# A macaron FFN–attention–FFN block: the second FFN's weighted product kept in PSUM with three "up" banks, one gate product moved earlier, and a new order in the middle

**Profile.** One profiled execution on the slowest core, in us unless ns is written; L12 is line 12 of the kernel. 1 busy time (PEld: TensorE's weight loads), 2 busy tenths in 40 slices (PEclk: granted clock), 3 DMA queues, 4 the chain that ended last, 5 costly groups with the idle time before them and its releaser, 6 DMA issues.

```text
span 1588.9 us, 48489 instructions
## 1 busy us (share of the span) xinstructions
PE 1520.2 (96%) x19224; PEld 996.8 (63%) x19224; DVE 1437.3 (90%) x2912; ACT 1254.2 (79%) x1764; POOL 1318.8 (83%) x924
## 2 busy tenths in 40 slices
PE   4999869999999999999999999999999999987998
PEld 3777535666666666666666666666666666654555
DVE  6657789999999999999999999999999998967897
ACT  4443577888888888888888888888888888885654
POOL 2566548999999999999999999999999997764666
PEclk9999999999999999999999999999999999999999
DMA  7333130212111121212121211111221212003443
GB/s 203 115 116 118 34 80 12 57 46 53 41 43 42 42 51 43 51 32 52 32 52 45 58 42 42 42 42 46 48 52 32 52 32 52 21 2 101 129 135 120
DMA packets 65727, 95.68 MB, mean 60 GB/s; under 512 B 11744, under 2 KB 24544, under 8 KB 65248
## 3 DMA queue, kind: packets, MB, share of 16 engines
q1 hardware_dynamic: 62416, 91.66, 21.9%
q10 hardware_dynamic: 3088, 0.92, 0.3%
HBM read 39.72 MB, written 2.36 MB: 26 GB/s over the span
## 4 chain that ended last, share of the span: by engine, by line
PE 83%; DVE 6%; issue 4%; POOL 3%; ACT 2%; DMA 1%; ACTq 0%; POOLq 0%; DVEq 0%
PE ps L1020 14%; PE ps L994 14%; PE ps L1021 14%; PE ps L1040 8%; PE ps L1042 8%; PE ps L1038 8%; PE ps L523 3%; PE ps L1009 3%; PE ps L1002 2%; PE ps L501 2%; POOL area L681 2%; PE ps L503 2%; PE ps L502 2%; PE ps L988 2%; PE ps L987 2%
## 5 line engine op out<-in xcount | busy, mean ns | idle before, releaser
L1384 POOL TENSOR_TENSOR area<-area 128x1024 f16<-128x1024 f32 (+1 forms) x512 | 833.5, 1647 | 81.7 <-ACT area L1301 72.6
L1172 DVE TENSOR_REDUCE area<-ps 128x1 f32<-128x512 f32 x1024 | 664.9, 684 | 11.2 <-PE ps L994 8.7
L1299 ACT ACTIVATE area<-ps 128x1024 f16<-128x1024 f32 x512 | 525.5, 1026 | 142.5 <-PE ps L1021 142.3
L1040 PE MATMUL ps<-cv_all,area 128*128 128x64 f16 x4096 | 457.3, 195 | 0.0
L1038 PE MATMUL ps<-cv_all,area 128*128 128x65 f16 x4096 | 455.5, 193 | 0.6 <-POOL area L1384 0.5
L1042 PE MATMUL ps<-cv_all,area 128*128 128x65 f16 x4096 | 454.2, 192 | 0.0
L1040 PEld LDWEIGHTS ps<-cv_all,area 128*128 128x128 f16 x4096 | 381.9, 97 | 78.9 <-issue 0.3
L1038 PEld LDWEIGHTS ps<-cv_all,area 128*128 128x128 f16 x4096 | 384.5, 97 | 60.1 <-issue 9.0
L994 PE MATMUL ps<-area 128*128 128x512 f16 x1024 | 388.5, 380 | 4.8 <-DVE area L1172 4.8
L1020 PE MATMUL ps<-area 128*128 128x512 f16 x1024 | 389.2, 380 | 3.6 <-DVE cv_all L1213 1.1
L1021 PE MATMUL ps<-area 128*128 128x512 f16 x1024 | 389.3, 380 | 0.0
(11 more groups left out here) (173 smaller groups left out, 2265.5 us busy)
## 6 DMA issues: line engine op xcount, KB each, us to landing
area<-area SPq DMA_DIRECT2D x384, 128.0 KB, 2.7
area<-f_w_rows_in_dram SPq DMA_DIRECT2D x126, 256.0 KB, 3.3
xg<-in_x SPq DMA_DIRECT2D x4, 512.0 KB, 9.3
out_x<-xg SPq DMA_DIRECT2D x3, 512.0 KB, 5.0
area<-in_wup SPq DMA_DIRECT2D x1, 1024.0 KB, 9.1
cs<-in_rope SPq DMA_DIRECT2D x1, 1024.0 KB, 9.9
area<-area SPq DMA_DIRECT2D x64, 2.0 KB
area<-in_wg SPq DMA_DIRECT2D x1, 512.0 KB, 7.9
```

Source lines behind the costliest of these rows:

```text
L1040: nc.tensor.matmul(o[:, 0:DH], p_hi[:, s % 4, c:c + P], latents[:, DH + 1:CV], start=False, stop=False, skip_group_check=True)
L1172: nc.vector.tensor_reduce(mx[:, hd, kh, qt:qt + 1], bank, AX.X, ALU.max).then_inc(s_mr, 1)
L1299: nc.scalar.activation(p_hi[:, s % 4, :], sc, ACT.Exp, scale=0.125).then_inc(s_e16, 1)
L1384: nc.gpsimd.tensor_tensor(p_lo[:, s % 4, c0:], src[:, (s // 2) % 2, :], p_hi[:, s % 4, c0:], ALU.subtract).then_inc(s_pp, 1)
```

**Timings so far.**

| what | value |
|---|---|
| median of 3 runs | 1592.28 us |
| profiled execution, its own time | 1590.73 us |
| its span | 1588.9 us |
| TensorE busy | 1520.2 us (96%) |
| VectorE busy | 1437.3 us (90%) |
| ScalarE busy | 1254.2 us (79%) |
| GpSimd busy | 1318.8 us (83%) |
| mean granted TensorE clock | 0.992 |

**Reference program.**

```python
def ffn(x):                                   # E = 8 experts, inner width 128
    weights = routing_weights(x, Wr, temperature)
    gate = einsum('btd,edi->beti', x, Wg)
    up   = einsum('btd,edi->beti', x, Wu)
    h    = silu(gate) * up
    e_out = einsum('beti,eid->betd', h, Wd)
    return einsum('bte,betd->btd', weights, e_out)

x = x + 0.5 * ffn(layernorm(x))
x = x + attention(layernorm(x))               # 16 heads of 64, rotary embedding, residual inside
x = x + 0.5 * ffn(layernorm(x))
```

**Change tried.** In the second FFN the weighted product is written over the up product in its PSUM bank, and both halves are made from there; the up banks are three (2, 3, 4). VectorE makes each low half one step later than its product and ahead of the next; GpSimd makes none. Steps 1, 5, 7 and 9 of the first three turns and the last two steps keep `hw` as float32 in SBUF and use the float32 down product. Some small routing temporaries move to SBUF, and the second norm's scratch to bank 5. In the first FFN, the second gate/up product is issued ahead of the transposition of the first weight rows, and the rest of the second norm runs after the first `hw`. The orders at the start of attention change.

```diff
-            hw = carve(2 * 512).rearrange("p (s n) -> p s n", s=2)
+            HW = 2 if name == "f1" else 3
+            hw = carve(HW * 512).rearrange("p (s n) -> p s n", s=HW)
...
+            WHOLE = (1, 5, 7, 9)
+            def in_fp32(i):
+                return first or i >= 16 * B - 2 or i < 16 * (B - 1) and i % 16 in WHOLE
+            def up_bank(i):
+                return 2 + i % (2 if first else 3)
...  # TensorE, gate_up: what the up bank waits for
-                            pe.wait_ge(read, i - 1)
+                        if bank < 2 or first:
+                            if i >= 2:
+                                pe.wait_ge(read, i - 1)
+                        elif i >= 3 and in_fp32(i - 3):
+                            pe.wait_ge(s_hw, i - 2)
+                        elif i >= 3:
+                            pe.wait_ge(s_hl, halves_up_to(i - 3))
...  # TensorE, down
-                        if first:
-                            last = nc.tensor.matmul(o, hw[:, b, tokens], wd32[:, e, :], ...
+                        if in_fp32(i):
+                            last = nc.tensor.matmul(o, hw[:, i % HW, tokens], wd32[:, e, :], ...
...  # TensorE, start of the first FFN
-   lambda: gate_up(0, 0, 0), lambda: pe.wait_ge(s_wcr, 1), lambda: weight_rows(0), lambda: row_on_all(0), lambda: gate_up(1, 0, 1),
+   lambda: gate_up(0, 0, 0), lambda: gate_up(1, 0, 1), lambda: pe.wait_ge(s_wcr, 1), lambda: weight_rows(0), lambda: row_on_all(0),
...  # ScalarE
-                        if not first:
+                        if not in_fp32(i):
-                            nc.scalar.copy(hw_hi[:, i % 3, :], hw[:, k % 2, :]).then_inc(s_hh, 1)
+                            nc.scalar.copy(hw_hi[:, i % 3, :], ps[:, up_bank(i), :]).then_inc(s_hh, 1)
...  # GpSimd
-                        if not first and i > 0 and low_by_pool(i - 1):
-                            nc.gpsimd.tensor_tensor(hw_lo[:, (i - 1) % 3, :], hw[:, 1 - k % 2, :], hw_hi[:, (i - 1) % 3, :],
-                                                    ALU.subtract).then_inc(s_hlp, 1)
...  # VectorE
-                    nc.vector.tensor_tensor(hw_lo[:, i % 3, :], hw[:, i % 2, :], hw_hi[:, i % 3, :], ALU.subtract).then_inc(s_hl, 1)
+                    nc.vector.tensor_tensor(hw_lo[:, i % 3, :], ps[:, up_bank(i), :], hw_hi[:, i % 3, :], ALU.subtract).then_inc(s_hl, 1)
...
+                        if not first and i > 0 and not in_fp32(i - 1):
+                            low_half(i - 1)
                         v.wait_ge(s_gw, i + 1)
                         v.wait_ge(s_u, i + 1)
-                        nc.vector.tensor_tensor(hw[:, b, :], gw[:, b, :], ps[:, 2 + b, :], ALU.mult).then_inc(s_hw, 1)
-                        if not first and i > 0 and not low_by_pool(i - 1):
-                            low_half(i - 1)
+                        h = hw[:, i % HW, :] if in_fp32(i) else ps[:, up_bank(i), :]
+                        nc.vector.tensor_tensor(h, gw[:, b, :], ps[:, up_bank(i), :], ALU.mult).then_inc(s_hw, 1)
+                        if first and i == 0:
+                            for f in second_norm:
+                                f()
...  # orders at the start of attention
-        pe_start = "trrlrrrrtrtrltrrrlrtlataaablaaaaaaaabtalralababmbbbrbSbb"
-        dve_start = "lrrlrrrrrrlNrNrNrNlraaalabaaaaaaaablalraababmbbblrbbb"
-        act_start = "nfnnhfhncxfcfnchfxxcnhfnxhnxxhfxcxfhhc"
-        pool_start = "ssoossssooossooossssoooos"
+        pe_start = "trrtlrrrtrrlrrtlrrtrlaaaatalaaabbtabaaalbalabaabmrrSbbbb"
+        dve_start = "lrrlrrrrrlNrNrNNrlrraaalaaaaabbabalaaalbaabaabmlrrbbbb"
+        act_start = "nfnnhfhncfxfnnhchxfccxnhfncfxhxcfxhxxh"
+        pool_start = "ssssoosoosssoooossoossoos"
```

More of the change, by code:

```diff
@@ L361, in temporaries @@
             def temporaries(p):
-                bank, small = (6, ps[:, 7, 256:256 + 3 * TB]) if p == 0 and not first else (5, ps[:, 4, 8 * GT:8 * GT + 3 * TB])
+                bank, small = (5, ps[:, 4, 8 * GT:8 * GT + 3 * TB]) if first else (6, ps[:, 7, 256:256 + 3 * TB]) if p == 0 else (5, r678)
                 parts = ps[:, bank, :].rearrange("p (c n) -> p c n", n=TB * E)
@@ L367, in ffn @@
             silu_warm = carve(1)
+            r678 = carve(3 * TB)
             t01 = carve(2 * TB * E).rearrange("p (a n) -> p a n", a=2)
@@ L386, in ffn @@
             lag = 0 if first else 2
[L387 to L394, removed]
             s_y = sem(name + "_y_added")
@@ L400, in ffn, with halves_up_to @@
             row_bank = (5, 7)
+            def in_fp32(i):
+                return first or i >= 16 * B - 2 or i < 16 * (B - 1) and i % 16 in WHOLE
+            def halves_up_to(i):
+                return sum(not in_fp32(n) for n in range(i + 1))
+            def up_bank(i):
+                return 2 + i % (2 if first else 3)
             def transposed(p, a):
@@ L459, in transpose @@
                         pe.wait_ge(s_wt, p)
+                        if p == 2:
+                            pe.wait_ge(s_rstd, 2)
                     for j in range(4):
@@ L495, in gate_up @@
                     cols = bass.ds(t * S + 512 * (k // E), 512)
-                    for w_h, w_l, bank, read, done in ((g_hi, g_lo, 0, s_si, s_g), (u_hi, u_lo, 2, s_hw, s_u)):
-                        if not (t == 0 and k < 2):
-                            pe.wait_ge(read, i - 1)
-                        o = ps[:, bank + b, :]
+                    for w_h, w_l, bank, read, done in ((g_hi, g_lo, b, s_si, s_g), (u_hi, u_lo, up_bank(i), s_hw, s_u)):
+                        if bank < 2 or first:
[5 more added lines that the diff above has]
+                            pe.wait_ge(s_hl, halves_up_to(i - 3))
+                        elif i == 2:
+                            pe.wait_ge(s_cx, 4 * B * PAIRS + 1)
+                        o = ps[:, bank, :]
                         nc.tensor.matmul(o, w_h[:, e, :], xt_hi[:, cols], start=True, stop=False)
@@ L518, in down @@
                         pe.wait_ge(s_wdl, 2)
-                        pe.wait_ge(*low_ready(i))
+                        pe.wait_ge(s_hl, halves_up_to(i))
                     for j in range(4):
                         o, tokens = ps[:, 6 + k // E, P * j:P * j + P], slice(P * j, P * j + P)
-                        if first:
-                            last = nc.tensor.matmul(o, hw[:, b, tokens], wd32[:, e, :], start=(e == 0 and j == 0), stop=(e == E - 1),
+                        if in_fp32(i):
+                            last = nc.tensor.matmul(o, hw[:, i % HW, tokens], wd32[:, e, :], start=(e == 0 and j == 0), stop=(e == E - 1),
                                                     skip_group_check=True)
@@ L575, in tensor @@
                              lambda: weights_ready(1), lambda: router(0), product, lambda: weights_ready(3), lambda: gate_up(0, 0, 0),
-                             lambda: pe.wait_ge(s_wcr, 1), lambda: weight_rows(0), lambda: row_on_all(0), lambda: gate_up(1, 0, 1),
+                             lambda: gate_up(1, 0, 1), lambda: pe.wait_ge(s_wcr, 1), lambda: weight_rows(0), lambda: row_on_all(0),
                              banks_ready, lambda: row_on_all(1)]
@@ L630, in turn @@
                             silu(i + 1, *((t, k + 1) if k < 15 else (t + 1, 0)))
-                        if not first:
+                        if not in_fp32(i):
                             act.wait_ge(s_hw, i + 1)
-                            if i > 0:
+                            if i >= 1:
                                 act.wait_ge(s_dn, i)
-                            nc.scalar.copy(hw_hi[:, i % 3, :], hw[:, k % 2, :]).then_inc(s_hh, 1)
+                            nc.scalar.copy(hw_hi[:, i % 3, :], ps[:, up_bank(i), :]).then_inc(s_hh, 1)
                         if first and k == 9:
@@ L640, in turn @@
                         if not last:
-                            if first and k in (0, 1):
-                                normed(t + 1, k)
+                            if first and k in ((1, 2) if t == 0 else (0, 1)):
+                                normed(t + 1, k - 1 if t == 0 else k)
                             if not first and t < B - 2 and k in (8, 8 + 1):
@@ L682, in turn @@
                                                 ALU.mult).then_inc(s_gw, 1)
-                        if not first and i > 0 and low_by_pool(i - 1):
-                            pool.wait_ge(s_hh, i)
-                            if i > 1:
-                                pool.wait_ge(s_dn, i - 1)
-                            nc.gpsimd.tensor_tensor(hw_lo[:, (i - 1) % 3, :], hw[:, 1 - k % 2, :], hw_hi[:, (i - 1) % 3, :],
-                                                    ALU.subtract).then_inc(s_hlp, 1)
                         if first and k == 11:
@@ L773, in low_half @@
                 def low_half(i):
-                    v.wait_ge(s_hh, i + 1)
-                    if i > 0:
+                    v.wait_ge(s_hh, halves_up_to(i))
+                    if i >= 1:
                         v.wait_ge(s_dn, i)
```

(35 more changed lines are left out.)

**Predicted.** TensorE was expected to set the pace in the second FFN. Gains of 5 us there, 1.5 at the first FFN's start and 0.5 in the middle sum to 7 us, from 1592.3 to 1585.3 us, range 1579 to 1590.

**Outcome.** The kernel now needs 0.88% less time.

The kernel after took 1577.41 us (median of 4 runs, 1576.23 to 1577.91), against 1591.37 for the kernel before over all its runs up to then: ratio 0.9912, 95% interval 0.9897 to 0.9928. That is 14.0 us faster, twice what was forecast and outside the range on its fast side. The profiled executions differ by 12.8 us of span, 1588.9 against 1576.1.

The account below looks back on a forecast made before the run.

Parts of the forecast that it names:

- the term for the orders: Middle, start of attention: the new order removes no work; counted as 0.5 us gained, uncertain by 3 us either way.
- the term for the second FFN: Second FFN: of TensorE's 12 us idle, 9 recovered and 4 paid back, 5 us net, shorter tail included.
- The prediction's mechanism: Second FFN, VectorE: 50 low halves with a PSUM operand take 0.68 us, not 1.12, relieving VectorE by about 24 us.
- The view that TensorE would set the pace in every turn: Second FFN: with VectorE relieved by about 24 us and a third up bank, TensorE should set the pace.
- The price of the 14 float32 down products: Second FFN, TensorE: each takes about 0.9 to 1.05 us against about 0.67 in float16, 3 to 5 us more.
- 4 of 9 recovered microseconds: Second FFN: 9 of TensorE's 12 idle us recovered, 4 paid back for float32 down products, 5 us net.
- The start of the first FFN: First FFN: a 2.4 us gate/up product leaves the place between the weight rows' copies; counted as 1.5 us gained.
- GpSimd's first multiplication: Start of first FFN: still waits for its DMA until 35.50, so the gain counts 1.5 us, not 2.4.
- The way to a slower kernel: Second FFN: VectorE's serial 2.1 us loop exceeds TensorE's 2.0, about 1596 us; slower by over 0.2% had chance 0.08.

**Why the prediction was wrong in size.**

The kernel became 14.0 us faster by the medians (1591.4 to 1577.4 us), where 7 were forecast. By the two profiled executions, 12.8 us apart, 5.4 us came from the second FFN, 5.2 from the new orders at the start of attention, and 2.2 from the start of the first FFN; the other 1.2 us are what these two executions differ from the medians. The main cause of the miss is the term for the orders, 4.7 us too small; the term for the second FFN was 2 us too small at equal clock.

**The orders in the middle: 0.5 us forecast, 5.2 measured. This is the step that failed.** The prediction said that the new order removes no work and counted 0.5 us. With the four order strings alone, in the old kernel, the stretch from the first FFN's last weighted product to attention's first score product took 60.4 us instead of 65.5, as in the changed kernel (60.3). An order removes no work, but it decides which engine stands still in its own queue. Before, ScalarE's queue read, from the timeline:

```profile
191.56 0.78 ACT L1340 ACTIVATE area<-ps,lnsb 128x512 f32<-128x512 f32 x1
194.73 1.05 ACT L1317 CAST area<-area 128x1024 f16<-128x1024 f32 x1 [2.39 <-POOL area L1391]
195.68 0.77 ACT L1340 ACTIVATE area<-ps,lnsb 128x512 f32<-128x512 f32 x1
196.35 1.64 ACT L1326 ACTIVATE area<-xg,minus_mean_both,rstd_both 128x128 f32<-128x128 f32 x4
197.89 1.03 ACT L1317 CAST area<-area 128x1024 f16<-128x1024 f32 x1
198.83 0.58 ACT L1347 CAST xt_hi<-ps 128x512 f16<-128x512 f32 x1
```

It waited 2.39 us for GpSimd's rotation sum (L1391), only to cast a rotated chunk (L1317). The copies of transposed activations (L1340), the next rows (L1326) and the casts of the latents (L1347) stood behind it, and VectorE's norm behind those. After the change:

```profile
189.86 0.76 ACT L1355 ACTIVATE area<-ps,lnsb 128x512 f32<-128x512 f32 x1
190.52 3.18 ACT L1341 ACTIVATE area<-xg,minus_mean_both,rstd_both 128x128 f32<-128x128 f32 x8
193.60 0.56 ACT L1362 CAST xt_hi<-ps 128x512 f16<-128x512 f32 x1
194.07 0.58 ACT L1362 CAST xt_lo<-ps 128x512 f16<-128x512 f32 x1
194.55 0.37 ACT L1365 CAST cv_all<-ps 128x256 f16<-128x256 f32 x1
194.81 1.05 ACT L1332 CAST area<-area 128x1024 f16<-128x1024 f32 x1
```

The latents' casts come before the rotation's, with no wait. Moving two of these casts behind the latents in the old kernel, and nothing else, gave 2.1 us at the end of the norm and 1.6 us at the first score. Putting two rotation products and two maxima behind the last latents, and nothing else, gave 1.2 us: that work falls into attention's first unit, where VectorE had 3.1 us idle before and 1.2 after. Of each of the two gains 1.0 us was left where the second FFN begins, and all 5.2 of the whole change were. The two add up to 2.8 of the 5.2 us at the first score; the rest belongs to the other parts of the new orders (a transposition and the latents earlier on TensorE, one rotation fewer inside the norm) or to the parts acting together, and was not taken apart. The trace of before showed the 2.39 us wait, and the prediction gave it no term: it did not follow which later work stood behind the waiting cast.

**The second FFN: 5 us forecast, 5.4 measured, and 7.0 with the second FFN changed alone.** The 5.4 us include a loss of 1.7 to the lower clock in the first turn, so 7.0 is the fair figure, and 5 was too small. The stage by turns, in us, each run cut at the same instructions; tail is the stretch from the second last product to the end:

| kernel | turns 1 / 2 / 3 | turn 4 / tail | stage |
|---|---|---|---|
| before | 39.1 / 36.8 / 36.1 | 27.9 / 8.6 | 148.5 |
| changed (clock 0.96 in turn 1) | 38.5 / 35.4 / 35.1 | 27.7 / 6.5 | 143.1 |
| only the second FFN changed | 36.8 / 35.4 / 35.1 | 27.7 / 6.5 | 141.5 |
| changed, product back in SBUF (clock 0.96 in turn 1) | 39.7 / 37.6 / 38.5 | 27.6 / 6.6 | 150.1 |
| changed, no float32 steps in turns 1 to 3 | 38.1 / 37.0 / 35.9 | 27.5 / 6.5 | 145.0 |

The prediction's mechanism, a low half slowed by its second SBUF input, was right, but it is one part of three. VectorE's low half had both inputs in SBUF and took 1.12 us; with one in PSUM it takes 0.69. With the product put back in SBUF and all else as changed, the stage took 7.0 us more, and the kernel 1585.1 us instead of 1577.4. In that run a low half that began just behind a GpSimd product of 1.26 us took 1.75 us, and the low halves that were slowed in this way add up to the growth of each turn. By the Trainium skill (SBUF — State Buffer, "Who interferes with whom") a VectorE instruction with two SBUF inputs contends with a GpSimd instruction that reads SBUF, as its second input comes through the shared read interface, while one with at most one SBUF input, outside the modes that use both ports, does not. The trace agrees: 1.75 us against 0.69 for the low half beside GpSimd, and at most 0.69 for all 50 of them once one input was in PSUM. Six of those 50 ran beside a GpSimd product for their whole length and took 0.68 us, as this one from the changed kernel's timeline:

```profile
1477.91 1.27 POOL L693 TENSOR_TENSOR area<-area 128x512 f32<-128x512 f32 x1 [1.32 <-ACT area L634]
1477.92 0.68 DVE L783 TENSOR_TENSOR area<-ps,area 128x512 f16<-128x512 f32 x1
```

The second part is the float32 steps. The view that TensorE would set the pace in every turn was wrong in the first three: without their float32 steps TensorE had less to do, but the kernel was 2.3 us slower by the medians and the stage 3.5 us longer at equal clock, as VectorE had 12 more low halves, each behind a cast, and TensorE waited 10.3 us for low halves instead of 4.8. Those three turns then took 111.0 us together, only 1.0 less than before, and 107.2 with the float32 steps at full clock. With the float32 steps but the product in SBUF they took 115.8, or about 114 if the lower clock cost the same 1.7 as in the changed kernel, against 112.0 before. So in these turns the float32 steps pay only with the operand in PSUM, and that operand pays little without them. The third part is the tail, 2.0 to 2.1 us shorter in all four runs of the table that have the last two steps in float32, whether the product lies in PSUM or not; no run of a changed kernel had those two steps in float16, so that they are its cause is argued and not shown. What the third up bank and the later low half are worth by themselves, and the new places of routing and second norm between the steps, no run shows; what these and the PSUM operand give in the first three turns without float32 steps is the 1.0 us.

The price of the 14 float32 down products was set at 3 to 5 us, and 4 of 9 recovered microseconds were to be paid back. Such a product takes 0.89 us to the next instruction and a float16 one 0.67, so 14 of them cost 3.1 us of TensorE's time. With a net gain of 7.0 us some 10 us were recovered and 3 paid: both terms of the sum were off by about 1 us, in the same direction.

**The start of the first FFN: 1.5 us forecast, 2.2 measured in one pair of executions.** The gate product moved ahead of the rows' copies; TensorE's first down product came 4.3 us earlier, and 1.94 us were given back waiting for VectorE's second product, behind the shifted norm. GpSimd's first multiplication, which the prediction took to stay held by its DMA until 35.50 us, began at 34.21. Over the profiled runs, the first FFN's last weighted product came at 176.0 us on average in the five kernels with the old start (174.8 to 178.0) and at 173.9 in the three with the new one (173.7 to 174.1). Part of this is clock: at the same granted clock of 0.86 over 28 to 40 us it came at 175.5 on average in four kernels with the old start and at 173.9 in one with the new. So the gain is 1.6 to 2.2 us, near the forecast; no run changed the start alone, and its two changes were not taken apart.

**The way to a slower kernel.** The forecast held against itself a chain of product, cast and low half on VectorE of 2.1 us a step, for a time of about 1596. The chain is real, and VectorE waits 18.2 us for ScalarE in the second FFN. But in the last turn it keeps TensorE's pace: two low halves start at 1566.57 and 1568.51, 1.94 us apart, and 14 steps take 27.7 us, 1.98 each, with TensorE busy throughout (28.0 of 28 us from 1542). In the other turns the four float32 steps cut it; without them the stage was still 3.5 us shorter than before.

**The range** of 1579 to 1590 gave the orders 3 us either way. That bound was the part that was too tight: 66 us of the span with 19 us of idle TensorE and 13 us of idle VectorE had room for more.

**What to carry to other kernels.**

Where a hand-made order acts on several engines, look in each engine's own queue for the wait that ends last and list what stands behind it: a cast that waits 2.4 us for another engine can delay all that stands behind it, needed or not. When VectorE's operation has both inputs in SBUF and GpSimd is busy, try to keep one of them in PSUM before taking work away; but price it together with what holds the stage next, since here in three turns it gave at most 1.0 us alone and 4.8 with the float32 steps. And a step that costs the busiest engine a little more can still pay if it takes a hand-over out of the chain that really sets the pace; take it out alone to see.

**What the runs showed of the hardware.**

The same instructions drew different clocks in different executions. In the second FFN's first turn, the same program stage ran at a granted clock of 0.96 (38.5 us) in one kernel and 1.00 (36.8 us) in another; at the start of the first FFN the same instructions ran at 0.86 and at 0.61 over 12 us, and the last weighted product there came at 176.3 and 178.0 us. In the second FFN's first turn both executions show the same lull, TensorE busy for 0.67 of 2 us. In the 2 us behind it the one was granted 0.79 and in the next 2 us 0.50, which is the lower level of 1.2 GHz; the other stayed at 1.00. Some 3.4 us at the lower level cost 1.7 us there, and some 6 us more of it cost 1.7 us at the start of the first FFN. Differences of 1 to 2 us between two single profiles of this kernel can be clock alone, so stages should be compared stage by stage, with the granted clock beside them.
